# Routing one iteration earlier, and the last scatters beside the tile table

**Profiler page.** The page is one execution under the profiler, slowest core; times in us unless marked ns, Lnnn a source line. Parts: engine busy times, 40 slices in busy tenths (PEclk is TensorE's granted clock), DMA queues, the critical chain, the costliest instruction groups (busy, mean ns, idle before and its releaser), DMA issues. The chain is left out here.

```text
span 1434.5 us, 34830 instructions
## 1 busy us (share of the span) xinstructions
PE 1128.5 (79%) x10915; PEld 857.9 (60%) x10916; DVE 1000.0 (70%) x2355; ACT 715.0 (50%) x1375; POOL 801.2 (56%) x910
## 2 busy tenths in 40 slices
PE   2678998999983068999999997158888888649997
PEld 1455666676652057779999996036666666425554
DVE  5677887888843169889888886377878887334452
ACT  2256766677672044445555553125556666424442
POOL 5221355666657465667777773877767760035553
PEclk9689999999996579999999998578999999959999
DMA  6262443332211056753434342655675542121221
GB/s 160 86 161 69 128 85 89 71 94 62 53 31 39 1 147 198 120 114 125 122 120 121 119 119 90 152 136 146 173 185 150 141 123 61 31 89 45 88 73 60
DMA packets 139478, 149.66 MB, mean 104 GB/s; under 512 B 39864, under 2 KB 114616, under 8 KB 139320
## 3 DMA queue, kind: packets, MB, share of 16 engines
q1 hardware_dynamic: 112624, 97.51, 24.2%
q0 software_dynamic: 17920, 37.84, 11.4%
q10 hardware_dynamic: 8800, 12.59, 3.1%
HBM read 83.90 MB, written 38.40 MB: 85 GB/s over the span
## 5 line engine op out<-in xcount | busy, mean ns | idle before, releaser
L463 ACT ACTIVATE l_pt<-l_ps_t 128x512 f32<-128x512 f32 (+1 forms) x512 | 244.7, 494 | 205.1 <-PE l_ps_t L888 201.4
L733 DVE TENSOR_REDUCE l_mx<-l_ps_s 128x2 f32<-128x512 f32 (+1 forms) x512 | 277.0, 550 | 97.8 <-PE l_ps_s L923 95.7
L1384 PE MATMUL cp_ps_g<-cp_xt,ro_wexp 128*128 128x256 f16 x1920 | 229.1, 277 | 10.6 <-ACT cp_xt L1314 9.5
L1384 PEld LDWEIGHTS cp_ps_g<-cp_xt,ro_wexp 128*128 x1920 | 187.0, 100 | 35.9 <-issue 12.4
L1220 POOL DMA_INDIRECT cp_rows<-moe_rows,cp_now x160 | 162.9, 1018 | 71.7 <-DVE cp_now L1273 32.6
L385 POOL DMA_INDIRECT l_picked<-expert_rows,l_slots x128 | 135.7, 1060 | 39.2 <-issue 37.7
L409 POOL DMA_INDIRECT row_tokens<-l_token_id,ro_pos x128 | 126.0, 984 | 42.4 <-issue 42.3
L1225 POOL TENSOR_TENSOR cp_a_lo<-cp_act_f,cp_a_hi 128x512 f16<-128x512 f32 x80 | 93.4, 1168 | 64.3 <-ACT cp_a_hi L1353 62.3
L923 PE MATMUL l_ps_s<-ro_wexp 96*128 96x256 f16 x512 | 103.3, 287 | 24.3 <-DMA ro_wexp<-l_nat 7.5
L1345 ACT ACTIVATE cp_sg<-cp_gate 128x512 f32<-128x512 f32 x80 | 50.4, 630 | 141.7 <-DVE cp_gate L1279 141.7
L1395 PE MATMUL cp_ps_y<-ro_wexp,cp_a_hi 128*128 x640 | 110.2, 274 | 4.9 <-POOL cp_a_lo L1225 2.4
(11 more groups left out here) (241 smaller groups left out, 2819.7 us busy)
## 6 DMA issues: line engine op xcount, KB each, us to landing
expert_rows<-cp_yout SPq DMA_DIRECT2D x80, 256.0 KB
l_cin<-in_ctxT SPq DMA_DIRECT2D x32, 256.0 KB
x<-l_yout SPq DMA_DIRECT2D x64, 128.0 KB
ro_wexp<-l_nat SPq DMA_DIRECT2D x48, 128.0 KB
ro_wexp<-l_nat SPq DMA_DIRECT2D x96, 64.0 KB
l_qs<-l_nat SPq DMA_DIRECT2D x48, 128.0 KB
l_ks<-l_nat SPq DMA_DIRECT2D x96, 64.0 KB
ro_raw<-in_gate_up ACTq DMA_DIRECT2D x10, 512.0 KB, 4.4
```

The costliest lines, as they stand in the source:

```text
L463: nc.scalar.activation(pt[:, h % 8], ps_t[:, at % 2, :, 0:span], ACT.Exp).then_inc(exp_done, 1)
L733: nc.vector.reduce_max(mx[:, n % 2, :, 8 * (k % 2) + k // 2], ps_s[:, at % 2, :, 0:span], AX_X).then_inc(max_done, 1)
L1384: last = nc.tensor.matmul(ps_g[:, b, m], route.wexp[:, bass.ds(e, 1), cols:cols + P].rearrange("p o n -> p (o n)"), xt[:, b, part, c], sta ...
```

**Timings so far.**

| | us |
|---|---|
| median of three runs | 1430.44 |
| lowest and highest | 1423.38, 1435.98 |
| span of the profiled execution | 1434.5 |
| PE busy | 1128.5 (79%) |
| DVE busy | 1000.0 (70%) |
| ACT busy | 715.0 (50%) |
| POOL busy | 801.2 (56%) |
| POOL, 128 scatters into the table (L409) | 126.0 |

**Reference program.**

```python
x = x + L0_xattn(layernorm(x), ctx, ctx, mask, ...)   # 16 heads of 16, 16 sequences of 256
x = x + L0_ffn(layernorm(x), ...)
x = x + L1_xattn(layernorm(x), ctx, ctx, ...)
x = x + L1_ffn(layernorm(x), ...)

def L0_ffn(x):                      # 16 experts, each token goes to its best 4
    logits = x @ router_w + router_b
    topv, topi = top_k(logits, 4)
    topw = softmax(topv)
    gate, up = split(x @ gate_up_proj[e] + gate_up_bias[e])
    act = (clip(up, -7, 7) + 1) * min(gate, 7) * sigmoid(1.702 * min(gate, 7))
    return sum over the token's experts e of topw * (act @ down_proj[e] + down_bias[e])
```

**Modification.** Logits and ranks of unit n move from iteration n + 3 to n + 2, and its scatters from n + 4 to n + 3, all eight at the head of GpSimd's step; its norm factors move from the head of iteration n + 2 to the end of n + 1. Attention runs two iterations fewer after the last unit. The last unit's scatters are issued in the tile table's block. The first two blocks end without a drain of GpSimd, and the wait for all scatters stands ahead of the token loads in the tiles' block. Constants that the tile table's block had built again are shared. Of the late experts, 8 to 11 are split in attention's iterations 14 and 15, 12 and 13 in the tile table's block, 14 and 15 beside the first tiles.

```diff
+LATE_FROM = 14
+SPLIT_AT = {(14, 4): 8, (14, 12): 9, (15, 4): 10, (15, 12): 11}
+LOAD_AT = {(14, 10): 10, (15, 2): 11, (15, 10): 12, (16, 2): 13}
...
-        ITERATIONS = range(-5, UNITS + (4 if routing else 1))
+        ITERATIONS = range(-5, UNITS + (2 if routing else 1))
...
-        with nc.Block() as block:
+        with nc.Block(no_gpsimd_drain=routing) as block:
...
-                if routing:
-                    sp.wait_ge(scattered, 16 * QTILES * TOP)
...
                 def step(u):
-                    n = u - 2
-                    if routing and live(n):
-                        pool.wait_ge(mv2_done, c1 + 2 * n + 2)
...
+                    if routing and live(u - 3):
+                        pool.wait_ge(pos_done, c1 + u - 2)
+                        pool.wait_ge(gp, 14)
+                        pool.wait_ge(table_set, 16)
+                        route.scatter(nc, u - 3)
                     n = u + 4
...
-                    if routing and live(u - 4):
-                        scatter(u - 4, 0)
                     if routing:
-                        first_norm(u + 4)
+                        first_factors(u + 4)
                         if u == -4:
                             constants()
+                        if live(u - 2):
+                            norm_low(u - 2)
+                        add_output_bias(u + 4)
+                        if live(u - 1):
+                            norm_factors_again(u - 1)
...
# ScalarE
-                        if routing and k == 13 and live(u - 2):
+                        if routing and k == 6 and live(u - 2):
                             turned(u - 2)
...
-                        if routing and k == 9 and live(u - 2):
+                        if routing and k == 3 and live(u - 2):
                             norm_again(u - 2)
-                        if routing and k == 11 and live(u - 2):
+                        if routing and k == 5 and live(u - 2):
                             norm_high(u - 2)
...
+                        if routing and (u, k) in SPLIT_AT:
+                            expert_high(SPLIT_AT[u, k])
+                        if routing and (u, k) in LOAD_AT:
+                            e = LOAD_AT[u, k]
+                            act.wait_ge(e_low, 2 * (e - 1))
+                            route.load_expert(act, e, e_loaded[e % 2])
...
# VectorE
-                        if routing and k == 2 and live(u - 3):
-                            add_router_bias(u - 3)
-                        if routing and k == 9 and live(u - 3):
-                            ranks(u - 3)
+                        if routing and k == 9 and live(u - 2):
+                            add_router_bias(u - 2)
+                        if routing and k == 14 and live(u - 2):
+                            ranks(u - 2)
...
-                        if routing and live(u - 3):
-                            if k == 3:
-                                best_four(u - 3)
-                            if k == 4:
-                                which_four(u - 3)
-                            if k == 5:
-                                one_hot(u - 3)
-                            if k == 6:
-                                count_taken(u - 3)
+                        if routing and live(u - 2):
                             if k == 9:
-                                pick_rank(u - 3)
+                                best_four(u - 2)
                             if k == 10:
-                                add_up(u - 3)
+                                which_four(u - 2)
+                                one_hot(u - 2)
                             if k == 11:
-                                place(u - 3)
+                                count_taken(u - 2)
+                            if k == 14:
+                                pick_rank(u - 2)
+                                add_up(u - 2)
+                            if k == 15:
+                                place(u - 2)
...
+                        if routing and (u, k) in SPLIT_AT:
+                            expert_low(SPLIT_AT[u, k])
...
# TensorE: the turn moves from k == 13 to 6, logits (u - 3, k == 2) to (u - 2, k == 9), ranks (u - 3, k == 9) to (u - 2, k == 14)
...
# the tile table's block
-        with nc.psum_tensor("ex_ps_c", [P, 2, P], F32) as ps_c, nc.Block() as block:
+        with nc.psum_tensor("ex_ps_c", [P, 2, P], F32) as ps_c, nc.Block(no_gpsimd_drain=True) as block:
...
+                route.scatter(nc, UNITS - 1)
...
+                for e in (12, 13):
+                    act.wait_ge(bank.named(f"e_loaded{e % 2}"), 32 * (e // 2 + 1))
+                    gu, dn = route.raw_parts(e)
+                    nc.scalar.activation(route.part(e, 0), gu, ACT.Copy, scale=WS).then_inc(bank.named("e_high"), 1)
+                    nc.scalar.activation(route.part(e, 2), dn, ACT.Copy, scale=WS).then_inc(bank.named("e_high"), 1)
+                for e in (14, 15):
+                    act.wait_ge(bank.named("e_low"), 2 * (e - 1))
+                    route.load_expert(act, e, bank.named(f"e_loaded{e % 2}"))
...
# the tiles' block
-                return EARLY + (i + 2) // 2 if isinstance(i, int) and 0 <= (i + 2) // 2 < LATE else None
+                return LATE_FROM + (i + 2) // 2 if isinstance(i, int) and 0 <= (i + 2) // 2 < LATE else None
...
+                    sp.wait_ge(route.scattered, 16 * QTILES * TOP)
                     for j in range(IDX):
                         load_tokens(j, first_loaded if j < 2 else second_loaded)
...
# Route
+    def scatter(self, nc, n):
+        for t in range(n * QT, n * QT + QT):
+            for k in range(TOP):
+                nc.gpsimd.indirect_dma_start(self.table, bass.IndirectOffsetOnAxis(ap=self.pos[:, t, k:k + 1], axis=0),
+                                             self.token_id[:, t:t + 1], None).then_inc(self.scattered, 16)
```

More of the change, by code:

```diff
@@ L121, in attention @@
         bo = sb("bo", [P, D])
-        ident = sb("ident", [P, P])
+        ident = route.ident if routing else sb("ident", [P, P])
         ident16 = sb("ident16", [P, P], BF16)
@@ L171, in attention @@
             rw = sb("rw", [P, KC, E]); rb = sb("rb", [P, E])
-            iota = sb("iota", [P, E]); region = sb("region", [P, E]); token_id = sb("token_id", [P, QTILES], I32)
+            iota = route.iota; region = route.region; token_id = route.token_id
             before = sb("before", [P, P], BF16)
@@ L251, in attention @@
             for k in range(H):
-                if routing and k == 2 and live(u - 3):
-                    s_at["logits", u - 3] = len(s_at)
-                if routing and k == 9 and live(u - 3):
-                    s_at["rank", u - 3] = len(s_at)
+                if routing and k == 9 and live(u - 2):
+                    s_at["logits", u - 2] = len(s_at)
+                if routing and k == 14 and live(u - 2):
+                    s_at["rank", u - 2] = len(s_at)
                 if live(u + 2):
                     s_at[u + 2, k] = len(s_at)
-                if routing and k == 13 and live(u - 2):
+                if routing and k == 6 and live(u - 2):
                     t_at["turn", u - 2] = len(t_at)
@@ L374, in constants @@
                         nc.gpsimd.iota(token_id[:], [[P, QTILES]], base=0, channel_multiplier=1).then_inc(gp, 1)
-                        pool.wait_ge(gp, 12)
+                        nc.gpsimd.iota(route.tile_id[:], [[0, 1]], base=0, channel_multiplier=1, allow_small_or_imprecise_dtypes=True).then_inc(gp, 1)
+                        pool.wait_ge(gp, 13)
                         nc.gpsimd.affine_select(out=before[:], in_=before[:], compare_op=ALU.is_ge, fill=1.0, base=0,
@@ L386, in gather, with first_factors @@
                                                              bass.IndirectOffsetOnAxis(ap=slots[:, n * QT + q, k:k + 1], axis=0)).then_inc(picked_up[n % 2], 16)
-                def first_norm(n):
+                def first_factors(n):
                     if live(n):
@@ L398, in first_norm, with add_output_bias @@
                         nc.gpsimd.tensor_tensor(shift[:], shift[:], rstd[:], ALU.mult).then_inc(shift_done, 1)
+                def add_output_bias(n):
+                    if live(n):
                         pool.wait_ge(xn_done, c1 + 2 * n + 2)
@@ L401, in first_norm @@
                         nc.gpsimd.tensor_tensor(xin[:, n % XB], xin[:, n % XB], bo[:].unsqueeze(1).to_broadcast([P, QT, D]), ALU.add).then_inc(xbo_done, 1)
[L403 to L410, removed]
@@ L412, in step, with norm_factors_again @@
-                def step(u):
-                    n = u - 2
-                    if routing and live(n):
-                        pool.wait_ge(mv2_done, c1 + 2 * n + 2)
[L416 to L423, removed]
+                def norm_factors_again(n):
+                    pool.wait_ge(mv2_done, c1 + 2 * n + 2)
+                    pool.wait_ge(xn2_done, c1 + 2 * n)
```

(86 more changed lines are left out.)

12 lines of the change are left out of this document (removed).

**Predicted.** After the first attention, GpSimd alone was taken to set the time where the change acts. The terms 25 + 9 - 5 = 29 us took the kernel from 1430 to 1401 us, between 1386 and 1418.

**Effect.** The edit cost 1.0% of the run time.

Over 12 runs of each kernel the changed one takes 1447.49 us (1439.88 to 1452.51) and the one before 1435.01 us: the ratio is 1.0103, with a 95% interval of 1.0073 to 1.0133. It is about 1% slower, where 1401 us was forecast.

What follows compares the result with a forecast made beforehand.

Steps and rivals of the forecast that it cites:

- the seam: After the last attention unit: positions some 4 us sooner, scatters beside the tile table, no drain; 25 us gained by estimate.
- the expert tiles: Expert stage: six of eight late experts' splits leave it, 11.5 us of VectorE's time, 9 us counted as gained.
- a part of 5: Attention: four splits in its last iterations, crowded routing on VectorE and eight scatters in a row; together 5 us lost.
- GpSimd's order: Attention: GpSimd has to issue eight scatters in a row before its next conversion; counted within the 5 us lost.
- The crowded second half: Attention: VectorE's routing operations crowd into each iteration's second half; counted within the 5 us lost.
- The rival that each of 16 iterations might get 3 us longer: Attention: crowding and scatter block lose 48 us against 34 gained, 1444 us; slower by over 1% had chance 0.04.

**Why the prediction was wrong.**

The main cause of the slower kernel is in attention, which ended 33 us later, more than the 21.5 us that the seam (from attention's last store to the first token load) and the expert tiles gave back. Half of the 33 us comes from the expert splits put into attention's last two iterations: with all late splits and their loads back beside the tiles and nothing else changed, the kernel took 1433.88 us instead of 1447.49, and the last four units 60.2 us instead of 77.8. The other half is one stop of TensorE at the turn from iteration 3 to 4: with the loads of experts 8 and 9 issued an iteration sooner the kernel took 1439.65 us, and with both edits 1427.63, against 1434.34 for the kernel before the change.

**The splits cost 16 us, not a part of 5.** The forecast took 5 us off for four splits in attention's last iterations and for the crowded routing together. This term failed. The forecast named no row for it, and engines that are not the limit on average (VectorE 70%, ScalarE 50% busy) still have no free slot for that: ScalarE's 1.6 us stood between two exponentials, TensorE waited for them, and VectorE stood before its own half, 11.2 us in all four. Then came a second cost. The granted clock, 1.00 in the interval before the first split, fell to means of 0.83, 0.77 and 0.69 in the next three, mixtures of 2.4 and 1.2 GHz, after TensorE had begun to stand between its matmuls: behind the start of the first split it was busy for 1.59 of 3.50 us, and in the 6.90 us after that the clock was 0.51. It was then busy 62.0 us for matmuls that took 50.8 us with the splits out, 11 us more for the same work. The Trainium skill, page "TensorE: Matmul & The Clock Gate", section "Part 1: The HAM clock gate", states that the gate lets through either all pulses or half of them; the trace agrees, with the same 16 matmuls of the attention output taking 1.07 us where the granted clock is 1.00 and 1.94 us in the 6.90 us where it is 0.51. With VectorE's half of each split three steps later the last four units still took 73.0 us, with the clock at 0.83, 0.83 and 0.82 in three of them, so VectorE's standing is only some 5 us of it. The loads of four experts came back out of attention together with the splits; that the splits and not the loads cost these 16 us is shown for the first of the three slow units, where the clock fell at 428.2 us and the first load was issued at 434.8, and argued for the other two, where no wait of the computing engines names a transfer.

**The stop behind iteration 3, 16.7 us, was not foreseen.** The forecast asked what the earlier scatters would do to GpSimd's order, and not what transfers they would meet. The first unit's scatters, one iteration earlier, met the loads of experts 8 and 9 and the copies of the next keys. The loads took 21.8 us instead of 8.1, the last key copy landed 17.5 us after its issue instead of 3.6, and TensorE stood 14.4 us before the scores that need it. With the loads issued an iteration sooner, and so out of the way, the copies still took 10.3 to 11.7 us and the stop was still 10 us. New beside the copies are then the scatters alone: with both edits the first unit's still landed up to 183.8 us, 16 us after the issue of the last of them had ended. That they cause all of the 10 us is argued: TensorE's wait for the copied keys is 4 us of it, and for another 3 to 5 us ScalarE and VectorE stand for something that the trace does not name. That the slow transfers are a matter of meeting, and of no particular order of the routing, two runs show: in the kernel before the change, the same loads moved among scatters took 16.2 us, and with both edits and a unit's scatters in two groups, one of them beside the key copies, these landed 4.0 to 7.5 us after their issue instead of 2.4 to 3.4 and the kernel was slower by 1.3%. The Trainium skill, page "DMA: Bandwidth & Descriptors", section "SWDGE vs HWDGE vs iDMA", states that each DMA engine takes GpSimd's queue and the others in turn; sharing in turns alone does not account for what the trace shows, since a unit's scatters write 4 KB and yet single packets of the load took up to 3.9 us. Why the first unit's scatters weigh so much more than those of later units is open.

**The seam gained 12 us, not 25.** The forecast let the last unit's positions come two iterations of routing sooner, put its scatters beside the tile table and dropped the drain of GpSimd. The direction was right: positions came 4 us sooner behind the last store, and the last scatters ran beside the tile table. The size was off by three terms. The low half of the normed rows, which waits behind a unit's scatters, was done 19 us after the last store and not 14, as GpSimd waited 0.9 us for the last unit's norm statistics and paused 3.1 us among the scatters. The last scatters, one of them 2.7 us longer than the rest, then ended 35.6 us after that store, not about 27. And the token loads wait for scatters to land: that took 8 us where about 3 was counted. With the late splits and the two expert loads beside them taken out it took 3.8 us, so up to 4 us of it are the same meeting of loads and scatters; with the scatters in two groups it took 6.6 us with no load about, so they are not all of it. The drain that the change takes away was worth under 1 us: before the change, the last scatter landed at 491.9 and the next block began at 492.8, so the 5 us there had been landing and not draining.

**The tiles gained 9.4 us, as forecast (9).** Taking six of eight late splits, 11.5 us of VectorE's time, off a stage in which it is 90% busy was worth nearly what they occupy. Over the runs it is 381.6, 384.2 and 387.6 us with the splits gone from there, and 389.5 to 398.1 with them there; the two pairs that differ in the late splits alone differ by 12.6 and 5.3 us, so that it came out so near 9 is partly luck.

**The crowded second half cost next to nothing.** The eight iterations from unit 3 to unit 11 took 184.3 us instead of 183.2. The rival that each of 16 iterations might get 3 us longer, by VectorE's crowding and the block of scatters, was wrong in its place, though the kernel did end on its side.

**What to carry to other kernels.**

Work moved into "slack" needs a slot in the order of each engine it touches and of the engine that waits for them; ask also whether the limiting engine will then stand often enough to lose its clock. When indirect transfers move in time, list the bulk loads and the copies on the critical path that they will now meet, and move the loads first. A write that a later block reads is paid at its landing, not at its issue.

**What the hardware showed unexpectedly.**

A scatter of 128 four-byte elements is issued in 1.26 us, but it lands late: by the traces' landings, the very last one 2.7 to 5.4 us after its issue ended in the five kernels with no expert load about, and 5.5 to 6.8 us in the three with 1.57 MB of them beside it.

A scatter's issue itself stretched to 3.62 us while VectorE made its halves of two expert splits (502.19 to 505.73 us). The three kernels that have these splits beside the last eight scatters show one scatter of 3.62 us each; in the three changed kernels without them none of the eight is over 1.0 us.

GpSimd's end of the tile table's block was signalled at 507.0 us, while four of its scatters were still running until 511.6 by the profile: its sequencer passes a block's end ahead of its indirect transfers. The next block's other engines start on it, which only the wait for landed scatters makes safe.

Copies within on-chip memory crawl beside scatters as well, with nothing of a bulk load about: iteration 3's key copies of 64 KB each took 10.3 us to land with the expert loads moved away, against 2.4 to 4.1 in the others of that kernel.
